# First attention's row maximum over key pairs: even scores plus relu of differences, instead of a maximum over all scores

**Profiler page.** How to read it: one execution, slowest core, us unless ns; L and a number is a source line. 1 busy time by engine, 2 the same in 40 slices (tenths; PEclk the granted TensorE clock), 3 DMA queues, 4 the chain that set the end, 5 groups by cost and what they waited for, 6 DMA issues and landing times. The chain is left out here.

```text
span 1167.7 us, 17940 instructions; the slowest of 8 cores (1142.7 to 1167.7 us)
## 1 busy us (share of the span) xinstructions
PE 936.5 (80%) x6828; PEld 377.8 (32%) x6828; DVE 887.4 (76%) x1645; ACT 506.7 (43%) x539; POOL 399.9 (34%) x439
## 2 busy tenths in 40 slices
PE   4894699888888988888997736686799999998742
PEld 2441133233332333333332224342243333332331
DVE  5645999799897988889994458746888888873186
ACT  1541045445444554454556602222156666666411
POOL 4113246365564646556455530012011111111220
PEclk8997889989898999999999966765599999998876
DMA  7498852332615134261113051024402332301221
GB/s 162 76 190 193 152 95 38 66 41 49 95 38 102 29 57 62 41 102 38 48 38 86 2 180 37 27 64 122 65 3 48 47 47 47 47 12 53 61 78 70
DMA packets 64603, 81.94 MB, mean 70 GB/s; under 512 B 21128, under 2 KB 37848, under 8 KB 64292
## 3 DMA queue, kind: packets, MB, share of 16 engines
q1 hardware_dynamic: 60276, 75.93, 33.2%
q10 hardware_dynamic: 3744, 4.59, 1.3%
q0 software_dynamic: 496, 0.26, 0.1%
HBM read 58.86 MB, written 20.72 MB: 68 GB/s over the span
## 5 line engine op out<-in xcount | busy, mean ns | idle before, releaser
L1141 ACT ACTIVATE Aprob<-Asc 128x1024 f32<-128x1024 f32 x256 | 261.2, 1023 | 276.8 <-DVE Asc L1202 275.9
L1155 DVE TENSOR_REDUCE Amx<-Amp 128x1 f32<-128x512 f32 x464 | 306.0, 681 | 25.9 <-PE Amp L1298 19.8
L1100 POOL TENSOR_TENSOR Anear<-Agates,tabs 128x484 f32<-128x484 f32 (+2 forms) x256 | 240.1, 941 | 232.5 <-DVE Asc L1202 201.9
L1155 DVE TENSOR_REDUCE Cmx<-Cmp 128x1 f32<-128x512 f32 (+3 forms) x276 | 174.4, 661 | 41.6 <-PE Cmp L1286 23.9
L1141 ACT ACTIVATE Cprob<-Csc 128x1024 f32<-128x1024 f32 (+4 forms) x176 | 149.8, 871 | 119.9 <-PE Csc L1252 119.8
L1202 DVE TENSOR_TENSOR Asc<-Asc,Anear 128x484 f32<-128x484 f32 (+2 forms) x256 | 153.9, 601 | 45.2 <-PE Asc L1260 26.7
L1292 PE MATMUL Amp<-AKA,AQA 99*128 99x512 bf16 (+9 forms) x528 | 155.5, 340 | 24.8 <-DVE Amx L1155 20.3
L1328 PE MATMUL Aop<-Aprob,values 128*17 128x256 f32 x2048 | 167.1, 402 | 7.2 <-ACT Aprob L1141 6.7
L1074 POOL TENSOR_SCALAR_AFFINE_SELECT Cprob<-Cprob 128x512 f32<-128x512 f32 x64 | 40.6, 634 | 247.2 <-ACT Cprob L1141 247.2
L1260 PE MATMUL Asc<-AQA,AKA 99*128 99x512 bf16 (+9 forms) x528 | 118.4, 328 | 7.4 <-ACT Aprob L1141 7.2
L1298 PE MATMUL Amp<-tabsb,item 128*128 128x306 bf16 (+3 forms) x348 | 104.1, 299 | 0.0
(11 more groups left out here) (219 smaller groups left out, 1031.5 us busy)
## 6 DMA issues: line engine op xcount, KB each, us to landing
Agates<-gate SPq DMA_DIRECT2D x16, 1024.0 KB, 9.0
AQA<-q SPq DMA_DIRECT2D x36, 128.0 KB
AKA<-k SPq DMA_DIRECT2D x36, 128.0 KB
CQA<-q SPq DMA_DIRECT2D x36, 128.0 KB
o<-group_out SPq DMA_DIRECT2D x64, 64.0 KB, 2.1
item<-o SPq DMA_DIRECT2D x4, 1024.0 KB, 5.4
tabs<-skew SPq DMA_DIRECT2D x32, 121.0 KB, 9.7
q<-parts SPq DMA_DIRECT2D x4, 768.0 KB, 12.9
```

Source lines behind the costliest of these rows:

```text
L1100: pool.tensor_tensor(near[:, u % 2, 0:hi - lo], gates[:, g, lo:hi], tabs[:, hg * G + g, place], ALU.mult).then_inc(s_prod, 1)
L1141: act.activation(prob[:, j % 2, heads[0]:heads[-1] + 1, lo:], score_view(u, heads, lo), ACT.Exp).then_inc(s_exp, 1)
L1155: vec.reduce_max(mx[:, lo // BANK, heads[0]:heads[-1] + 1, i], max_bank(n, u)[:, 0:len(heads) * (hi - lo)].rearrange("p (g c) -> p g c", g ...
```

**Starting point.**

- time before, median of 3: 1175.26 us (1160.66 to 1183.58)
- the profiled execution: 1169.41 us, span of its slowest core 1167.7 us
- TensorE matmul busy: 936.5 us (80%)
- VectorE busy: 887.4 us (76%)
- ScalarE busy: 506.7 us (43%)
- GpSimd busy: 399.9 us (34%)

**Task.**

```python
# first attention: 16 heads of 16 channels, 1024 tokens a sequence
gate_out   = gate_a * (gate_b * gru_const - 1.0) + 2.0       # one number per query and head
scores     = einsum('bhid,bhjd->bhij', q, k) * scale + gate_out * pos_bias[None]
attn       = softmax(scores, axis=-1)                        # over the 1024 keys
x = x + attention_a(layernorm(x));  x = x + ffn(layernorm(x))
x = x + attention_b(layernorm(x));  x = x + ffn(layernorm(x))   # attention_b is causal, its maximum is left as it was
```

**Change tried.** For each query row the kernel now treats the 512 pairs of neighbouring keys: the maximum of a pair is the even score plus relu(odd score less even score). The front makes the differences of neighbouring keys in two bfloat16 parts (GpSimd, then a store and a load), and the bfloat16 bias table holds even entries and differences in turn. For a unit of 128 queries and one head, TensorE writes the even scores (contraction rows 0 to 63) in one bank and the differences (contraction rows 64 to 120) in another, each with its bias; ScalarE takes the relu of the differences into SBUF, for every fourth unit VectorE does; one VectorE instruction then adds the even scores and takes the maximum. A group has 32 units. In the turns there is one pair of banks, so the differences of a unit wait for the relu of the unit before, and its even scores for that unit's maximum. For the first group there are four pairs. Three sets of query and key buffers replace four, and the parts of the keys' products that are kept for the maxima are the first four of six.

```diff
-QSLOT = (0, 0, 0, 1, 1, 2)
-KSLOT = (0, 1, 2, 0, 1, 0)
+QSLOT = (0, 0, 1, 2, 0, 1)
+KSLOT = (0, 1, 0, 0, 2, 1)
+EVEN_ROWS = 4 * D
+COPY_ROW = K_FAR
+K_ODD = COPY_ROW + D
+SETS = 3
...
+                def key_differences(b, m):
...
+                    pool.tensor_tensor(diff[:], pair[:, :, 1], pair[:, :, 0], ALU.subtract).then_inc(s_kd, 1)
...
+                    pool.tensor_copy(dparts[:, m, 0], diff[:]).then_inc(s_kd, 1)
...
+                    pool.tensor_tensor(dparts[:, m, 1], diff[:], dparts[:, m, 0], ALU.subtract).then_inc(s_kd, 1)
...
+        OWN = 4
+
+        def above_by_vector(u):
+            return u % OWN == OWN - 1
...
+        todo_m = max_units() if causal else [(i, (g,), 0, N) for i in range(NT) for g in range(G)]
...
+        def pair_banks(n, u):
+            at = u % 4 if n == 0 else 0
+            both = mp if at == 0 else (op[:] if at == 3 else sc[:, at - 1]).rearrange("p (k c) -> p k c", k=2)
+            return both[:, 0], both[:, 1]
...
+                def odd_above(n, u):
+                    if above_by_vector(u):
+                        return
+                    act.wait_ge(s_diff, MU * n + u + 1)
+                    act.wait_ge(s_max, MAX_0 + MU * n + u - 1)
+                    act.activation(above[:, u % 2], pair_banks(n, u)[1], ACT.Relu).then_inc(s_above, 1)
+
+                def odd_after(n, u):
+                    if u == 0:
+                        odd_above(n, 0)
+                    if u + 1 < MU:
+                        odd_above(n, u + 1)
...
+                    for i, (u, *_) in enumerate(steps):
+                        maxima = [] if causal else planned(i, b, hg)
+                        for m in maxima[:2]:
+                            odd_after(m[0], m[3])
+                        if u is not None:
...
+                            act.activation(prob[:, j % 2, heads[0]:heads[-1] + 1, lo:], score_view(u, heads, lo),
+                                           ACT.Exp).then_inc(s_exp, 1)
...
                 def max_unit(n, u):
                     i, heads, lo, hi = todo_m[u]
...
+                        if above_by_vector(u):
+                            vec.wait_ge(s_diff, MU * n + u + 1)
+                            vec.wait_ge(s_max, MAX_0 + MU * n + u - 1)
+                            vec.tensor_scalar(above[:, u % 2], pair_banks(n, u)[1], 0.0, None,
+                                              ALU.max).then_inc(s_above_dve, 1)
+                        vec.wait_ge(s_max_mm, MU * n + u + 1)
+                        wait_above(vec, MU * n + u)
+                        vec.tensor_tensor_reduce(out=above[:, u % 2], in0=pair_banks(n, u)[0], in1=above[:, u % 2],
+                                                 scale=1.0, scalar=LOWEST, op0=ALU.add, op1=ALU.max,
+                                                 accum_out=mx[:, 0, heads[0], i:i + 1]).then_inc(s_max, 1)
+                        return
...
+                def bias(bank, i, g, hg, odd):
+
+                    c0, c1 = max(0, P * i - BEFORE), min(N, P * (i + 1) + BEFORE)
+                    at = c0 - P * i + BEFORE
+                    head = hg * G + g
+                    x = pe.matmul(bank[:, c0 // 2:c1 // 2], DGB[:, i, g, :], tabsb[:, head, at + odd:at + c1 - c0:2],
+                                  start=False, stop=True, skip_group_check=True)
+                    if c1 < N and not odd:
+                        x = pe.matmul(bank[:, c1 // 2:], DGB[:, i, g, :],
+                                      tabsb[:, head, NEAR:NEAR + 1].to_broadcast([P, (N - c1) // 2]),
+                                      start=False, stop=True, skip_group_check=True)
+                    return x
...
+                def differences(n, u):
...
+                    if n > 0:
+                        wait_above(pe, MU * n + u - 1)
+                    elif u > 3:
+                        wait_above(pe, u - 4)
+                    at = n % SETS
+                    pe.matmul(pair_banks(n, u)[1], QA[at][EVEN_ROWS:K_ODD, g, i * P:(i + 1) * P],
+                              DA[at][EVEN_ROWS:K_ODD, g, :], start=True, stop=True, skip_group_check=True)
...
+                def pair_scores(n, hg, u):
...
+                        pe.wait_ge(s_max, MAX_0 + MU * n + u)
+                    at = n % SETS
+                    even = pair_banks(n, u)[0]
+                    pe.matmul(even, QA[at][0:EVEN_ROWS, g, i * P:(i + 1) * P], KA[at][0:EVEN_ROWS, g, 0::2],
+                              start=True, stop=True, skip_group_check=True)
+                    if u + 1 < MU:
+                        differences(n, u + 1)
+                    bias(even, i, g, hg, 0).then_inc(s_max_mm, 1)
+                    if u + 1 < MU:
+                        i, (g,), *_ = todo_m[u + 1]
+                        bias(pair_banks(n, u + 1)[1], i, g, hg, 1).then_inc(s_diff, 1)
```

More of the change, by code:

```diff
@@ L83, in score_units, with max_units @@
     return units
-def max_units(causal):
+def max_units():
     units = []
     for i in range(NT):
-        end = P * (i + 1) if causal else N
+        end = P * (i + 1)
         for half in range((end + BANK - 1) // BANK):
@@ L143, in build_kernel @@
             tabs = first.enter_context(nc.sbuf_tensor("tabs", [P, H, NEAR], F32))
-            tabsb = first.enter_context(nc.sbuf_tensor("tabsb", [P, H, NEAR], BF16))
+            tabsb = first.enter_context(nc.sbuf_tensor("tabsb", [P, H, NEAR + 2], BF16))
             tables_in = [[life.enter_context(nc.semaphore(f"{name}_in{hg}")) for hg in range(HG)]
@@ L218, in front_a @@
     s_qk_out = [life.enter_context(nc.semaphore(f"fa_qk_out{j}")) for j in range(QK)]
+    s_kd_out = [life.enter_context(nc.semaphore(f"fa_difference_out{m}")) for m in range(KE)]
     s_g_out = life.enter_context(nc.semaphore("fa_gate_out"))
@@ L223, in wait_parts_stored @@
             eng.wait_ge(s_qk_out[j], 16 * (b + 1))
+        for m in range(KE):
+            eng.wait_ge(s_kd_out[m], 16 * (b + 1))
     def wait_gates_stored(eng, b):
@@ L236, in load_tables @@
         heads = slice(hg * G, (hg + 1) * G)
-        for way, dst, landed in ((0, tabsb, bf16_tables_in[hg]), (1, tabs, f32_tables_in[hg])):
+        for way, dst, landed, columns in ((0, tabsb, bf16_tables_in[hg], NEAR + 1),
+                                          (1, tabs, f32_tables_in[hg], NEAR)):
             skewed = skew[way][heads, 0:STRIP * (RELW - 1)].rearrange("h (r w) -> r h w", w=RELW - 1)
             for first in range(0, P, STRIP):
-                sp.dma_start(dst[first:first + STRIP, heads],
-                             skewed[:, :, P - first:P - first + NEAR]).then_inc(landed, 16)
+                sp.dma_start(dst[first:first + STRIP, heads, 0:columns],
+                             skewed[:, :, OFFSET - first:OFFSET - first + columns]).then_inc(landed, 16)
     with nc.cleanup_on_exit(), ExitStack() as ctx:
@@ L253, in front_a @@
         onehot = sb("onehot", [BUCKETS, 2, RELW], F32)
-        row_bf16 = sb("row_bf16", [H, RELW], BF16)
+        row_plain = sb("row_plain", [H, RELW], F32)
+        row_pairs = [sb(f"row_pairs{n}", [H, RELW], BF16) for n in range(2)]
         row_f32 = sb("row_f32", [H, RELW], F32)
@@ L311, in front_a @@
         s_rows = sem("table_rows_copied")
+        ROW_COPIES = 4
+        s_pairs = sem("table_differences")
+        s_kd = sem("key_differences")
+        KD = 3
         s_strip = sem("table_strips_stored")
@@ L358, in store_strips @@
                 def store_strips():
[L360 to L363, removed]
+                    sp.wait_ge(s_rows, ROW_COPIES)
+                    strip = skew[1].rearrange("h (r w) -> h r w", w=RELW)
+                    sp.dma_start(strip, row_f32[:].unsqueeze(1).to_broadcast([H, STRIP, RELW])).then_inc(s_strip, 16)
+                    sp.wait_ge(s_pairs, 2)
+                    strip = skew[0].rearrange("h (r w) -> h r w", w=RELW)
+                    for parity, row in enumerate(row_pairs):
+                        sp.dma_start(strip[:, parity::2, :],
+                                     row[:].unsqueeze(1).to_broadcast([H, STRIP // 2, RELW])).then_inc(s_strip, 16)
                 def load_first_group():
-                    queries, keys, landed = first_group
+                    queries, keys, landed, differences = first_group
                     wait_stored(sp, 0)
                     sp.wait_ge(s_far_out, 16)
-                    sp.wait_ge(s_ones, 2)
+                    sp.wait_ge(s_ones, 3)
                     qrows = q1[0, :, 0:G * D, :].rearrange("s (h d) n -> s d h n", h=G)
@@ L376, in load_first_group @@
                         sp.dma_start(keys[rows], krows[KSLOT[slot]]).then_inc(landed, 16)
+                    sp.dma_start(queries[COPY_ROW:COPY_ROW + D], qrows[0]).then_inc(landed, 16)
+                    drows = kd1[0, :, 0:G * D, :].rearrange("s (h d) n -> s d h n", h=G)
+                    for row, part in ((EVEN_ROWS, 0), (EVEN_ROWS + D, 0), (COPY_ROW, 1)):
```

(146 more changed lines are left out.)

112 lines of the change are left out of this document (62 added, 50 removed).

**Estimate beforehand.** The prediction took VectorE as the bound, with TensorE close behind. Gains of 14 us in seven groups and 13 us in the first group's maxima, less 5 us in the front, made 22 us: 1153 us, range 1115 to 1190.

**Effect.** New time over old: 1.0601, so slower.

| | before | with the change |
|---|---|---|
| time, median | 1172.97 us (1160.66 to 1183.58) | 1238.29 us (1233.72 to 1243.84) |
| ratio to before | | 1.0601, 95% interval 1.0542 to 1.0660 |
| profiled execution, and span of its slowest core | 1169.41, 1167.7 us | 1233.72, 1232.0 us |
| TensorE matmul / VectorE / ScalarE busy | 936.5 / 887.4 / 506.7 us | 969.2 / 794.4 / 604.5 us |

A forecast was written before the change was run, and what follows sets the result against it.

The forecast's parts named there:

- gives up some 15 us a group: VectorE, per group: drops 43.6 us of reductions, gets 28 us of add-and-maximum passes and relus, freeing some 15 us.
- 0.70 us, as assumed: VectorE: each of the 32 add-and-maximum passes a group over 512 columns was put at 0.70 us.
- blocks TensorE for 1.2 us: Turns: a VectorE relu behind the near addition holds TensorE's next differences 1.2 us, 8 times a group, or 10 us.
- 0.6 + 0.7 us, less an even matmul: Turns: VectorE relu and near addition, about 0.6 + 0.7 us, less the even matmul, given as 1.2 us blocked.
- 2 us of gain are left a group: Turns: little of the 15 us freed reaches the end; 2 us for each of seven groups, 14 us gained.
- The first group's maxima gain 13 us: First group: its VectorE-bound maxima shrink from 43 to about 30 us, a gain of 13.
- the front loses 5: Front: differences, their store and more loads cost 5 us.
- The slower side: Turns: blocking and delayed exponentials cost 4 us net a group, 28 less 8 gained ahead: 1195 us; chance of slower 0.20.
- the 28 us: Slower case, turns: 4 us net a group lost to blocking of TensorE and the exponentials' delay, 28 us in all.
- counted on this only as a possibility: TensorE: streams two times 512 columns a unit as before, perhaps overlapped, as the two matmuls use different contraction rows.

**Why the prediction was wrong.**

**The main cause.** The kernel became 6% slower because every fourth unit's relu stands in VectorE's queue behind the near addition of the same step, and that addition needs scores that TensorE has only just computed. TensorE, in turn, may not write the next differences before the relu has emptied their bank. So TensorE stands still for 1.1 us, and the step takes 3.31 us where one with a ScalarE relu takes 1.83. With all relus on ScalarE the kernel took 1148.78 us, 0.9861 of the time before (0.9798 to 0.9924); with the same relus on VectorE but queued ahead of the near addition, 1166.08 us; with twice as many in the place that the change chose, 1315.16 us in one execution (the kernel before took 1164.89 us beside these three, and the change put 70 us on it, 63 to 77 by the interval of its ratio). It is mainly the place in the queue, not the amount of VectorE's work: of the 86 us between the change and all relus on ScalarE, 69 went away with the place alone.

The Trainium skill (PSUM — Partial Sum Buffer, section "Engine vs sequencer instructions") says that the queues of ScalarE, VectorE and GpSimd are strictly first in, first out. The trace agrees: the relu's input was written by 484.94 us, in the step before, and VectorE then idled 0.51 us for the near addition's scores; the relu started only at 486.65 us, behind that addition (486.07 to 486.74).

**Step by step.**

- *VectorE is the bound before the change, and gives up some 15 us a group.* Right: VectorE fell from 92 to 67% busy in the turns. The add-and-maximum, with the read of its accumulator, took 0.70 us, as assumed.
- *A VectorE relu blocks TensorE for 1.2 us, eight times a group.* The mechanism was right. As written, the terms (0.6 + 0.7 us, less an even matmul of 0.34) give 1.0 us and not 1.2; TensorE idled 1.1 us, seven times a group, since the last unit of a group has no next differences. The price was 1.48 us: the matmuls of the even scores and of the differences otherwise run side by side (both from 484.14 to 484.54 us), and a late relu makes the second follow alone, about 0.36 us more.
- *Of 15 us freed, less 10 blocked, 2 us of gain are left a group.* This is the step that failed. It set a stop of TensorE against free time of VectorE. But with VectorE relieved, TensorE becomes the bound after a few us: with no relu on VectorE, TensorE was 92 and 97% busy in two stretches, and the six turns from the second to the seventh took 373.2 us against 395.6 before, a gain of 3.7 us a turn, not 15. Against these 3.7 us stand 7 x 1.48 = 10.4 us of stops a turn. That gives a loss of 6.7 us a turn; measured were 51.4 / 6 = 8.6 us, and the 1.9 us between them are not taken apart.
- *The first group's maxima gain 13 us, the front loses 5.* The front lost 5.1 us (first maximum at 110.0 instead of 104.9 us); the forecast of 5 was right, though no row stood behind it. The maxima alone, from the first to the copy, fell from 41.7 to 33.2 us, so 8.5 instead of 13; with no relu on VectorE they took 28.9 us, 12.8 less than before. But the first turn that follows grew by 18.6 us (from 70.8 to 89.4), so the gain never arrived. With no relu on VectorE it still grew by 13.1 us (from the copy at 138.1 to the turn's end at 222.0). On the slowest core's trace TensorE idles 5.7 us there for the DMA that brings the negated maxima into the queries, and 10.0 us in the kernel with no relu on VectorE: with the change, three transfers of 8 KB took 10.7 us to land, where the same core took 1.9 us before, while the DMA engines were busy with the tables. That the DMA is the cause there was read from the traces and not tried in a run. TensorE's wait in that turn, with the change (us in total, times, longest):

```profile
PE Asc L1406 <- DMA first_queries<-AmT: 5.7, 1, 5.7
```

- *The slower side: 1195 us, through more blocking and delayed exponentials.* The sign and half of the mechanism were right, but the 28 us set for the seven turns that carry maxima were 70 us (18.6 and 51.4). The exponentials played no part that shows: between 240 and 680 us TensorE's matmuls of scores waited 4.6 us for them in all, and with still more relus on ScalarE the kernel was faster.

What the two matmuls side by side gain may be partly lost again. The Trainium skill (TensorEngine Tiling (Array Packing), section "Key Properties") says that a change of the tiling mode drains TensorE. The trace is in line with that: behind the two half-height matmuls, at a granted clock of 1.00 (484 to 490 us), the weight load of the full-height bias starts only 0.23 us after the weight loads before it have ended, with no engine to wait for; in the kernel before, such a bias's weights were loaded 0.04 us behind the start of the weight load before it (502.03 and 501.99 us). No run here takes that apart, so how much of the full TensorE it makes up stays open.

```profile
484.47 0.10 PEld L1416 LDWEIGHTS Amp<-tabsb,item 128*128 128x128 bf16 x1 [0.23 <-issue]
```

**What to carry to other kernels.**

Before work is moved to the idle engine, look at its place in that engine's queue: what stands ahead of it, and who is held until it is done. In this kernel VectorE's freed time was worth only what TensorE, the next engine, had to spare (3.7 us a turn, not 15), so sum up the next bound before setting costs and gains against each other. A relu that is ready one step early should be issued there: here the same work, queued ahead of the near addition, was worth some 69 us.

**What the runs showed of the hardware.**

- Two matmuls on different contraction rows (0 to 63 and 64 to 120) into two banks started 0.00 to 0.01 us apart and took 0.39 to 0.40 us each, about as long as one alone (0.37 us). The Trainium skill (TensorE: Matmul & The Clock Gate, "Part 3: Packing small matmuls — row/col tiling") describes matmuls on distinct row groups of the array as running concurrently; the trace agrees. The forecast had counted on this only as a possibility.
- A maximum that also adds comes as two instructions on VectorE: 0.689 us for 128x512 with one operand in PSUM, and 0.083 us for reading the accumulator. The read starts 0.07 us before the first ends, so the pair takes 0.70 us (484.86 to 485.56 us):

```profile
484.86 0.69 DVE L1293 CUSTOM_DVE_ANT_0 Aabove<-Amp,Aabove 128x512 f32<-128x512 f32 x1
485.48 0.08 DVE L1293 DVE_READ_ACCUMULATOR2_ANT Amx<- 128x1 f32 x1
```
